# A two-layer graph network kernel: gate stages of each node chunk moved to consecutive steps

### Which function is being tuned?

```python
h = relu(layernorm(x))
# layer 1: x = x + segment_sum((h @ W.T + b)[src] * edge_weight, dst)
h = relu(layernorm(x))
msg_input = concatenate([h[src], h[dst]], axis=1)
for t in range(4):                       # edge types
    m = relu(msg_input @ W1[t] + b1[t]) @ W2[t] + b2[t]
    msgs += where(edge_type == t, m, 0)
agg = segment_sum(msgs, dst)
i_r, i_z, i_n = split(agg @ W_ih.T + b_ih, 3)
h_r, h_z, h_n = split(h @ W_hh.T + b_hh, 3)
r, z = sigmoid(i_r + h_r), sigmoid(i_z + h_z)
n = tanh(i_n + r * h_n)
x = x + (1 - z) * n + z * h
```

### What was edited?

A chunk's gate stages move from steps 1 to 11 after it is complete to steps 0 to 7. The products with the node's own features are issued one step before the aggregate is ready, into banks of their own, and the products with the aggregate finish them. Signals are given for each gate by itself. The blend is written (1-z)n + zh, with zh and 1-z worked out before the tanh. VectorE's list has the addition and the gate work ahead of the next group's total; ScalarE's has the row copies last. The last group goes through total, relu, sums and addition in two parts, and its bank assignment differs.

```diff
--- before.py
+++ after.py
@@ -1345,8 +1345,16 @@
             return c if r == 0 and 0 <= c < NCH else None
 
         STEPS0 = NOCT + 3
-        STEPS1 = NGRP + 12
-        U_AGG, U_AGGC, U_GATE, U_RZ, U_PRE, U_TANH, U_NEW, U_OUT, U_ADD, U_ST = 1, 1, 3, 3, 5, 5, 7, 8, 9, 11
+        STEPS1 = NGRP + 8
+        U_HID, U_AGG, U_AGGC, U_GATE, U_RZ, U_PRE, U_TANH, U_NEW, U_OUT, U_ADD, U_ST = -1, 0, 0, 1, 1, 2, 2, 4, 4, 5, 7
+        LASTG, LAST_SEM = NGRP - 1, s_g0[0][0]
+        LAST_SEEN = gathered0((NOCT - 1) // R0 * R0, 0) + 16
+        LAST_T = GT - 3
+
+        LAST_SUM = pb[2][:, 512 - KEYS:512]
+
+        def chunk_bank(c):
+            return pb[2 if c == NCH - 1 else 7]
 
         SEEN0, WEIGHED0 = 3, 1
 
@@ -1750,8 +1758,9 @@
                     k = g * GT + t
                     if k in alone1 or k >= NTILE:
                         continue
+                    signal = LAST_SEM if g == LASTG and t == LAST_T else s_g1[g % R1]
                     eng.indirect_dma_start(slot1(g % R1)[:, t, :], None, p_rows,
-                                           bass.IndirectOffsetOnAxis(src4_t[:, k:k + 1], 0)).then_inc(s_g1[g % R1], 16)
+                                           bass.IndirectOffsetOnAxis(src4_t[:, k:k + 1], 0)).then_inc(signal, 16)
 
         def f1_sp(eng):
             for k in ("st_p", "st_q"):
@@ -1821,7 +1830,22 @@
                 eng.tensor_scalar(hotT[:, g % HT, :], key_rows[o % 2][:, half * GT * P:(half + 1) * GT * P], part[:, :], None,
                                   ALU.is_equal).then_inc(s["hot1"], 1)
 
+            def total_last():
+                g = LASTG
+                r_, j = alone1[NTILE - 1]
+                got = pb[2 + g % 2][:, :].rearrange("p (t d) -> p t d", d=D)
+                eng.wait_ge(s["exp1"], g + 1)
+                eng.wait_ge(s["out1"], g - 1)
+                eng.wait_ge(r_.sem[j % 2], r_.here(j))
+                eng.tensor_tensor(rows[:, g % 2, LAST_T + 1], got[:, LAST_T + 1], r_.rows_of(j), ALU.add)
+                eng.wait_ge(s_g1[g % R1], gathered1(g) - 16)
+                eng.tensor_tensor(rows[:, g % 2, 0:LAST_T], got[:, 0:LAST_T], slot1(g % R1)[:, 0:LAST_T], ALU.add).then_inc(s["sum1"], 1)
+                eng.wait_ge(LAST_SEM, LAST_SEEN)
+                eng.tensor_tensor(rows[:, g % 2, LAST_T], got[:, LAST_T], slot1(g % R1)[:, LAST_T], ALU.add).then_inc(s["sum1"], 1)
+
             def total(g):
+                if g == LASTG:
+                    return total_last()
                 eng.wait_ge(s["exp1"], g + 1)
                 eng.wait_ge(s_g1[g % R1], gathered1(g))
                 if g >= 2:
@@ -1838,22 +1862,25 @@
             d, n_, z, r = gru[:, 4, :], gru[:, 3, :], gru[:, 2, :], gru[:, 1, :]
 
             def candidate(c):
-                eng.wait_ge(s["u_rz"], c + 1)
+                eng.wait_ge(s["u_rz"], 2 * c + 1)
                 if c:
                     eng.wait_ge(s["u_out"], c)
-                seq(eng, eng.scalar_tensor_tensor(d, pb[7][:, 128:128 + CW], bg[:, 5:6], r, ALU.add, ALU.mult))
-                eng.tensor_tensor(d, pb[7][:, 0:CW], d, ALU.add).then_inc(s["u_pre"], 1)
+                eng.wait_ge(s["u_gate"], 3 * c + 2)
+                seq(eng, eng.scalar_tensor_tensor(d, chunk_bank(c)[:, 128:128 + CW], bg[:, 5:6], r, ALU.add, ALU.mult))
+                eng.tensor_tensor(d, chunk_bank(c)[:, 0:CW], d, ALU.add).then_inc(s["u_pre"], 1)
+                eng.wait_ge(s["u_rz"], 2 * c + 2)
+                eng.tensor_tensor(r, h1b[:, c % 3, :], z, ALU.mult)
+                seq(eng, eng.tensor_scalar(z, z, -1.0, 1.0, ALU.mult, ALU.add))
 
             def blend(c):
                 eng.wait_ge(s["u_tanh"], c + 1)
-                seq(eng, eng.tensor_tensor(d, h1b[:, c % 3, :], n_, ALU.subtract))
-                seq(eng, eng.tensor_tensor(d, d, z, ALU.mult))
-                eng.tensor_tensor(d, d, n_, ALU.add).then_inc(s["u_new"], 1)
+                seq(eng, eng.tensor_tensor(d, n_, z, ALU.mult))
+                eng.tensor_tensor(d, d, r, ALU.add).then_inc(s["u_new"], 1)
 
             def add_x(c):
                 eng.wait_ge(s["u_out"], c + 1)
                 eng.wait_ge(s["upd_st"], c * 16 + 16)
-                eng.tensor_tensor(o_st[0:CW, :], pb[0][0:CW, 0:D], xs[0:CW, c, 0:D], ALU.add).then_inc(s["u_add"], 1)
+                eng.tensor_tensor(o_st[0:CW, :], pb[7][0:CW, 384:384 + D], xs[0:CW, c, 0:D], ALU.add).then_inc(s["u_add"], 1)
 
             def add_up(g):
                 if g == 0:
@@ -1861,19 +1888,17 @@
                     eng.wait_ge(s["c_pe"], NCH)
                 if g % NG == 0:
                     base[:] = bases(eng, g * GP, NG * GP)
-                eng.wait_ge(s["out1"], g + 1)
-                for p in range(GP):
-                    if g or p:
-                        eng.wait_ge(s["acc1"], g * GP + p)
+                for i in range(GP):
+                    p = GP - 1 - i if g == LASTG else i
+                    if g == LASTG or i == 0:
+                        eng.wait_ge(s["out1"], g + 1 + i)
+                    if g or i:
+                        eng.wait_ge(s["acc1"], g * GP + i)
                     a = accs[:, bass.ds(base[g % NG * GP + p] * T, KEYS)]
-                    eng.tensor_tensor(a, pb[4 + g % 2][:, p * KEYS:(p + 1) * KEYS], a, ALU.add).then_inc(s["acc1"], 1)
+                    eng.tensor_tensor(a, LAST_SUM if g == LASTG and p else pb[4 + g % 2][:, p * KEYS:(p + 1) * KEYS], a, ALU.add).then_inc(s["acc1"], 1)
 
             base = []
             for g in range(-3, STEPS1):
-                if 0 <= g + 1 < NGRP:
-                    total(g + 1)
-                if g + 3 < NGRP:
-                    hots(g + 3)
                 if 0 <= g - 1 < NGRP:
                     add_up(g - 1)
                 if (c := chunk_at(g, U_ADD)) is not None:
@@ -1882,26 +1907,37 @@
                     candidate(c)
                 if (c := chunk_at(g, U_NEW)) is not None:
                     blend(c)
+                if 0 <= g + 1 < NGRP:
+                    total(g + 1)
+                if g + 3 < NGRP:
+                    hots(g + 3)
 
         def f1_act(eng):
             eng.activation(tiny[:, 1:2], tiny[:, 0:1], ACT.Sigmoid)
 
             def relu(g):
                 eng.wait_ge(s["sum1"], g + 1)
-                eng.activation(rows[:, g % 2], rows[:, g % 2], ACT.Relu).then_inc(s["relu1"], 1)
+                if g < LASTG:
+                    eng.activation(rows[:, g % 2], rows[:, g % 2], ACT.Relu).then_inc(s["relu1"], 1)
+                    return
+                first = rows[:, g % 2, 0:LAST_T + 2:LAST_T + 1]
+                eng.activation(first, first, ACT.Relu).then_inc(s["relu1"], 1)
+                eng.wait_ge(s["sum1"], g + 2)
+                eng.activation(rows[:, g % 2, LAST_T], rows[:, g % 2, LAST_T], ACT.Relu).then_inc(s["relu1"], 1)
 
             def agg_copy(c):
                 eng.wait_ge(s["u_agg"], c + 1)
                 if c:
-                    eng.wait_ge(s["u_gate"], c)
-                eng.activation(gru[:, 0, :], pb[6][:, 0:CW], ACT.Copy).then_inc(s["u_aggc"], 1)
+                    eng.wait_ge(s["u_gate"], 3 * c)
+                eng.activation(gru[:, 0, :], chunk_bank(c)[:, 256:256 + CW], ACT.Copy).then_inc(s["u_aggc"], 1)
 
             def gates(c):
-                eng.wait_ge(s["u_gate"], c + 1)
+                eng.wait_ge(s["u_gate"], 3 * c + 1)
                 if c:
                     eng.wait_ge(s["u_new"], c)
-                eng.activation(gru[:, 1, :], pb[6][:, 128:128 + CW], ACT.Sigmoid, bias=brz[:, 0:1])
-                eng.activation(gru[:, 2, :], pb[6][:, 256:256 + CW], ACT.Sigmoid, bias=brz[:, 1:2]).then_inc(s["u_rz"], 1)
+                eng.activation(gru[:, 1, :], pb[0][:, 0:CW], ACT.Sigmoid, bias=brz[:, 0:1]).then_inc(s["u_rz"], 1)
+                eng.wait_ge(s["u_gate"], 3 * c + 3)
+                eng.activation(gru[:, 2, :], pb[6][:, 0:CW], ACT.Sigmoid, bias=brz[:, 1:2]).then_inc(s["u_rz"], 1)
 
             def tanh(c):
                 eng.wait_ge(s["u_pre"], c + 1)
@@ -1914,15 +1950,15 @@
             eng.wait_ge(s["st_p"], PQ_STORED)
             row_numbers(eng, rows_act1, 0, place_tab1)
             for g in range(-1, STEPS1):
+                if (c := chunk_at(g, U_TANH)) is not None:
+                    tanh(c)
                 if g + 1 < NGRP:
                     relu(g + 1)
-                rows1(eng, rows_act1, g)
-                if (c := chunk_at(g, U_TANH)) is not None:
-                    tanh(c)
                 if (c := chunk_at(g, U_AGGC)) is not None:
                     agg_copy(c)
                 if (c := chunk_at(g, U_RZ)) is not None:
                     gates(c)
+                rows1(eng, rows_act1, g)
 
         def f1_pe(eng):
             eng.wait_ge(s["acc0"], NOCT)
@@ -1943,52 +1979,70 @@
                 eng.wait_ge(s["relu1"], g + 1)
                 if g >= 2:
                     eng.wait_ge(s["acc1"], (g - 1) * GP)
-                last = min(GT, NTILE - g * GT) - 1
```

(63 more changed lines are left out.)

### Where does the old version spend its time?

How to read it: one execution, slowest core, us unless ns; L and a number is a source line. 1 busy time by engine, 2 the same in 40 slices (tenths; PEclk the granted TensorE clock), 3 DMA queues, 4 the chain that set the end, 5 groups by cost and what they waited for, 6 DMA issues and landing times.

```text
span 2906.6 us, 37040 instructions
## 1 busy us (share of the span) xinstructions
PE 1337.3 (46%) x6646; PEld 1149.0 (40%) x6646; DVE 907.5 (31%) x2567; ACT 568.3 (20%) x1508; POOL 1533.3 (53%) x1622
## 2 busy tenths in 40 slices
PE   1223343334333432333442465665556665665656
PEld 1222232222222321223332455555555555555555
DVE  3612121122121211222221343433434444333444
ACT  1512221222211221222240111111111111111111
POOL 7365555454554654455516555555555555555551
PEclk9856565556555655565575777767777778677788
DMA  5212212221212222211222233333333333333332
GB/s 135 81 49 65 64 56 58 61 63 58 58 55 65 63 58 60 61 55 55 76 70 72 77 87 85 89 89 83 87 85 88 89 85 89 86 87 83 89 90 60
DMA packets 188009, 215.34 MB, mean 74 GB/s; under 512 B 59418, under 2 KB 134335, under 8 KB 187270
## 3 DMA queue, kind: packets, MB, share of 16 engines
q0 software_dynamic: 51488, 105.55, 13.6%
q1 hardware_dynamic: 128072, 104.79, 12.6%
q10 hardware_dynamic: 8210, 2.59, 0.4%
HBM read 176.33 MB, written 36.41 MB: 73 GB/s over the span
## 4 chain that ended last, share of the span: by engine, by line
SPq 49%; issue 35%; PE 9%; ACT 2%; DVE 2%; another core or an unknown queue 1%; DMA 1%; DVEq 0%; ACTq 0%
SPq L464 23%; SPq L479 10%; SPq L1767 5%; SPq L443 5%; PE bank L1938 4%; PE bank L1949 3%; SPq L1717 1%; SPq L1725 1%; PE bank L1962 1%; SPq L1773 1%; SPq L895 1%; SPq L1785 0%; DMA hotT<-h_tab 0%; ACT accs L1556 0%
## 5 line engine op out<-in xcount | busy, mean ns | idle before, releaser
L1369 POOL DMA_INDIRECT accs<-h_tab,src_t x748 | 707.2, 945 | 645.0 <-PE bank L1639 371.0
L1938 PE MATMUL bank<-qwin,hotT 128*128 128x128 f32 x1662 | 325.5, 358 | 571.4 <-issue 518.5
L1639 PE MATMUL bank<-accs 128*125 128x133 f32 x1662 | 341.9, 379 | 429.3 <-ACT accs L1545 158.6
L1938 PEld LDWEIGHTS bank<-qwin,hotT 128*128 128x128 f32 x1662 | 281.9, 256 | 607.0 <-issue 564.0
L1639 PEld LDWEIGHTS bank<-accs 128*125 128x125 f32 x1662 | 318.1, 279 | 477.3 <-issue 303.0
L1753 POOL DMA_INDIRECT G<-p_tab,src_t x324 | 307.9, 950 | 282.5 <-DVE rows L1831 124.5
L1753 POOL DMA_INDIRECT edge<-p_tab,src_t x324 | 307.5, 949 | 225.7 <-DVE rows L1831 111.0
L1545 ACT ACTIVATE accs<-accs,edge 128x128 f32<-128x128 f32 x748 | 239.6, 390 | 728.4 <-issue 728.4
L1949 PE MATMUL bank<-hot,rows 128*128 128x128 f32 x1662 | 309.9, 349 | 13.9 <-ACT rows L1891 9.9
L1949 PEld LDWEIGHTS bank<-hot,rows 128*128 128x128 f32 x1662 | 293.1, 264 | 14.7 <-ACT rows L1891 10.1
L1396 DVE COPY accs<-edge 128x8 f32<-128x8 f32 x104 | 18.4, 177 | 766.1 <-PE bank L1639 483.7
(11 more groups left out here) (179 smaller groups left out, 1429.7 us busy)
## 6 DMA issues: line engine op xcount, KB each, us to landing
w1a<-p_tab ACTq DMA_DIRECT2D x1920, 0.5 KB
hotT<-h_tab SPq DMA_DIRECT2D x1802, 0.5 KB
qwin<-q_tab SPq DMA_DIRECT2D x416, 64.0 KB
hotT<-h_tab ACTq DMA_DIRECT2D x1536, 0.5 KB
w1a<-p_tab SPq DMA_DIRECT2D x1290, 0.5 KB
nodew<-key_tab SPq DMA_DIRECT2D x52, 256.0 KB
nodehot<-key_tab SPq DMA_DIRECT2D x52, 256.0 KB
accs<-h_tab,src_t POOLq DMA_INDIRECT x748
```

What stands on the lines that cost most here:

```text
L1369: eng.indirect_dma_start(slot0(o % R0)[:, t, 0:D], None, table, bass.IndirectOffsetOnAxis(src_t[:, k:k + 1], 0)).then_inc(s_g0[o % R0][t / ...
L1639: ins = eng.matmul(pb[SUM_BANK[o % 4]][0:CW, 0:FW], ones_of(o % HR)[:, t, :], slot0(o % R0)[:, t, :], start=t == 0, stop=t == last)
L1938: ins = eng.matmul(pb[2 + g % 2][:, t * D:(t + 1) * D], hotT[:, g % HT, t * P:(t + 1) * P], qwin[:, g % NG, t // PR, :], start=True, stop= ...
```

### How long did it take before?

| | |
|---|---|
| median of 3 runs | 2911.16 us (2903.64 to 2925.46) |
| profiled execution, and its span | 2908.3 us, 2906.6 us |
| busy share: PE, PEld, DVE, ACT, POOL | 46%, 40%, 31%, 20%, 53% |
| mean granted TensorE clock | 0.683 |
| 2000 to 2200 us: PE, DVE, ACT, POOL busy | 117.30, 78.27, 26.60, 112.06 us |
| 2860 to 2891 us: PE, DVE, ACT, POOL busy | 24.96, 21.94, 7.62, 0.00 us |
| 2891 to 2907 us: PE, DVE, ACT, POOL busy | 7.89, 5.66, 3.11, 0.00 us |

### What was expected?

The prediction took the issuing of copies, mainly SyncE's, to bound the second stage: 0 us from the body and 3 to 4 us off the tail, giving 2907 us, range 2890 to 2930 us.

### Did it help?

The edit cost 1.9% of the run time.

The kernel after takes 2963.14 us, median of 10 runs (2951.54 to 2978.29), against 2908.51 us for the kernel before in 10 runs (2889.63 to 2925.46). The ratio is 1.0188, with an interval of 1.015 to 1.0226. The prediction was 2907 us with 2890 to 2930 us as its range.

A forecast was written before the change was run, and what follows sets the result against it.

The forecast's parts named there:

- SyncE sets the pace of the second stage: Second message stage: issuing copies, not gate arithmetic, sets the pace; the chain of waits lies on SyncE for 49%.
- The same work on SyncE takes the same time, so the body costs 0 us more: Second stage's body, 200 groups at some 6.4 us: SyncE's work is unchanged, so it keeps its pace, 0 us.
- ScalarE's waits for TensorE ahead of its row copies as the way to a slower kernel, about 2960 us: Second stage: some 4 us of ScalarE's wait reaching TensorE in a quarter of 50 chunks costs 50 us; little weight.
- The tail gains 3 to 4 us: Tail of the last chunk: dropped waits, earlier products, shorter candidate and blend, split last group save 3 to 4 us, 0.1%.
- The weight of moving VectorE's list: Second stage: VectorE does the addition and gate work before the next total; named without a size.

The follow-up runs named there:

- the fills: Two fills of an unused tile on GpSimd behind each group's gathers, added to the kernel after (2779.9 us) and to the kernel before (2776.32 us).

### Why was the prediction wrong?

The kernel was expected at 2907 us and took 2963.14 us. The main cause is VectorE's new order, the addition and the gate work ahead of the next group's total. Alone in the kernel before, this reordering took the ratio to 1.0182 (1.0139 to 1.0226), the whole loss of the change, 1.0188 (1.015 to 1.0226), though on another chip. How it acts is argued from the traces: it changes when GpSimd's gathers go, and these slow the issue of SyncE.

Three terms are used below. The total is VectorE's addition of the gathered rows; it frees the ring slot that GpSimd fills next. The stretch is the time from the total of group 20 to that of group 196. A slow step of SyncE is one of 0.6 to 1.6 us between the starts of two of its instructions.

- **SyncE sets the pace of the second stage: right.** The profile shows 0.3 us of waits of SyncE between 1600 and 2860 us before, and 8.1 us between 1600 and 2900 us after, so the stretch is the sum of its issue times. But 23 of the 49% of the span that the prediction read as SyncE's in the chain are line 464, the row copies of the first stage. The Trainium skill, Perfetto Trace Analysis, section What "DMA-bound" means, names an issuing engine's sequencer that is solid with DMA issues as one form of being DMA-bound; by that rule, this stage is DMA-bound. The trace agrees as far as SyncE's list goes, where copies and the register moves between them follow each other without waits and TensorE, the busiest engine, is at 61% of the 1204 us.
- **The same work on SyncE takes the same time, so the body costs 0 us more: wrong, and this is the step that failed.** SyncE issues the same copies, and 176 groups took 1204 us instead of 1142 us. Its issue has two speeds: seven row copies took 2.35 us between gathers and 5.98 us when they began in a run of eight. The time in slow steps rose from 633 to 682 us, the rest from 509 to 522 us; of the 62 us the window loads took 43, while the row copies as a whole took 640 us both times. The evidence was in the trace before the change: six copies in 5.46 us were read as SyncE's speed, though seven took 2.26 us ten microseconds earlier in the same timeline. ScalarE was read in the same way: nine copies in 6.49 us made it look full, though ten had taken 3.16 us.
- **Why slow time rose, as far as known.** Inside a run of gathers (starts 1.25 us apart) SyncE was slow for 13% of the first, 61% of the third and 94% or more from the fifth on. GpSimd refills a ring slot when VectorE's total has emptied it, so the spacing of the totals decides how long the runs are. Four gathers take 5 us. The totals came 5.6 to 7.3 us apart before; after, the shortest gap in a chunk was 3.6 us, and 82% of the gathers stood in runs of six or more instead of 45%. With the gathers of two groups released together, the first of them later, and nothing else changed, the kernel before became 2.6% slower. With 1.28 us of pause behind each group's gathers, the kernel after took 2779.9 us and the kernel before 2776.32 us on the same chip, ratios 0.9573 and 0.9549. So the work of the new gate stages is not what costs the time: it fits into 6.1 us per group, where the kernel after took 6.84 us. That the two are equal shows less, since GpSimd's own list set the pace of both.
- **ScalarE's waits for TensorE ahead of its row copies as the way to a slower kernel, about 2960 us: its time came true, its mechanism didn't.** With VectorE's order alone in the kernel before, ScalarE's list was the old one and the whole loss was there, so the loss doesn't need it. With ScalarE's copies put back alone in the kernel after, the ratio was 1.0233 (1.017 to 1.0296), no better than with them last; that run had 28.1 us of new waits of SyncE for the output store, so whether ScalarE's list adds to the loss in the kernel after stays open.
- **The tail gains 3 to 4 us: right.** From the total of group 206 to the end it took 15.7 us instead of 19.2 us; the first sigmoid came 0.82 us behind the first gate product instead of 1.64 us. Its single terms weren't measured apart. It is 0.1% of the time and was lost in the body's 62 us.
- **The weight of moving VectorE's list was not worked out.** The prediction named the new order and gave it no price. VectorE was busy for 40% of the stretch and had time to spare; what counts is when its totals come.

Open points. Putting VectorE's order back in the kernel after recovered only half of the loss (1.0098, 1.0059 to 1.0137), so the new order is enough for the whole loss but isn't the only way to it: some other part of the change costs 1% without it, with a shortest gap between totals of 4.65 us, and which part wasn't found. The length of the runs alone doesn't order all kernels: with ScalarE's copies put back, long runs were rarer and the kernel stayed slow. With the gathers of every even group held back further in the kernel after, the share in runs of six or more stayed at 0.79 and the ratio was 1.03, so later gathers cost time too. And the fills do two things at once, they break up runs and they keep GpSimd from waiting for totals; they show that the time hangs on when the gathers go, not which of the two counts for more. The share of slow steps was 55% of the stretch with the fills as in the kernel before, and a third of what they saved stood outside slow steps.

### What carries over to other kernels?

Where one engine's copy issue sets the pace, look for its speed in several places of the timeline, not in one, and note what the other queues do there; a mean over both speeds hides what a change can shift. Before reordering an engine with time to spare, ask which of its results release another engine's transfers, and whether these will now come in bunches. A deliberate pause on the engine that issues gathers can pay: two idle fills per group were worth over 4% here, where releasing the gathers of two groups together cost 2.6%.

### What did the runs show of the hardware?

- While GpSimd issued indirect gathers back to back, one every 1.25 us, SyncE and ScalarE often started one instruction in about 0.70 us, register moves among them, and often in the same beat. In the kernel before, SyncE's slow steps were 633 of 1142 us. From 2.5 us after the start of GpSimd's last gather on only single slow steps occurred, none within the row copies (seven copies in 2.2 us). No run here shows what the engines share that makes them slow.
- VectorE's waits end with the slow steps. Of its 97 waits over 1 us for TensorE's sums in the kernel after, some 70% ended within 0.6 us of the end of a series of slow steps of 2 us or more, the median 3.06 us after the last of these matmuls. No run here shows which of the two holds the other.
- The Trainium skill, DMA: Bandwidth & Descriptors, section Issuing engines are not separate DMA queues, says that starting transfers from several engines saves only the sequencer's time to start them, which is usually small beside the transfer. The first half wasn't tested here. That the time to start them is small doesn't hold for this stage: it set the pace, at 0.34 us for a row copy between gathers (2.35 us for seven) and 0.85 us in a run of them (5.98 us for seven). The transfers' own time wasn't measured beside it.
